# Gated delta recurrence on eight cores: VectorE's solve buffers placed in a PSUM bank, and one copy for both turned error groups

### What is the reference?

```python
def step(S, ins):
    qt, kt, vt, at, bt = ins
    err = jnp.einsum('bhvk,bhk->bhv', S, kt) - vt
    Sn = at[..., None] * S - bt[..., None, None] * err[..., None] * kt[:, :, None, :]
    ot = jnp.einsum('bhvk,bhk->bhv', Sn, qt)
    return (Sn, ot)
```

### What was edited?

X (terms and right sides) and ERR (errors) become views of PSUM bank 3, which no other engine uses in the recurrence; VectorE clears X itself. Y goes: the second half of the solve uses the first half's rows of X again. EFK goes: the effects are multiplied in place, in PSUM. The two turned groups and the effects now share bank 1; the effects are laid out with key and query parts as the outer dimension. ScalarE copies both turned groups with one instruction of 256 elements, after both transposes. Semaphore counts follow.

```diff
-        DOT_FIRST, DOT_SECOND, W_BANK, EFF_BANK, GRAM_BANK, STATE_BANK = (0, 4), 1, 2, 2, 5, 6
-        EFF_AT = P
+DOT_FIRST, DOT_SECOND, W_BANK, SOLVE_BANK, GRAM_BANK, STATE_BANK = (0, 4), 1, 2, 3, 5, 6
+EFF_AT = GN * P
...
-        X = cut(NP * C * (HALF + 1)).rearrange("p (n t c) -> p n t c", n=NP, t=C)
-        Y = cut(NP * HALF * (HALF + 1)).rearrange("p (n t c) -> p n t c", n=NP, t=HALF)
-        ERR = cut(2 * NP * C).rearrange("p (u n t) -> p u n t", u=2, n=NP)
-        EFK = cut(NP * C).rearrange("p (n t) -> p n t", n=NP)
+        TERMS = NP * HALF * (HALF + 1)
+        X = PS[:, SOLVE_BANK, 0:2 * TERMS].rearrange("p (f n t c) -> p f n t c", f=2, n=NP, t=HALF)
+        ERR = PS[:, SOLVE_BANK, 2 * TERMS:2 * TERMS + NP * C].rearrange("p (n t) -> p n t", n=NP)
...
@@ ScalarE
             def errors_turned(m):
-                for g in range(GN):
-                    wait(act, errors_turned_ready, GN * m + g + 1)
-                    wait(act, effects_ready, m)
-                    wait(act, state_change_ready, 2 * (m // NB - 1))
-                    nc.scalar.activation(WT[:, m // NB % 2, g], PS[:, W_BANK + g, 0:P], ACT.Copy).then_inc(errors_turned_kept, 1)
+                wait(act, errors_turned_ready, m + 1)
+                wait(act, effects_ready, m)
+                wait(act, state_change_ready, 2 * (m // NB - 1))
+                nc.scalar.activation(WT[:, m // NB % 2].rearrange("p g v -> p (g v)"), PS[:, W_BANK, 0:GN * P],
+                                     ACT.Copy).then_inc(errors_turned_kept, 1)
...
@@ TensorE, effects
                 wait(pe, errors_ready, m)
+                wait(pe, errors_turned_kept, m)
...
-                    wait(pe, errors_turned_kept, GN * (m - 1) + g + 1)
...
@@ TensorE, errors_turned
+                wait(pe, errors_turned_kept, m)
                 for g in range(GN):
-                    wait(pe, errors_turned_kept, GN * (m - 1) + g + 1)
-                    nc.tensor.transpose(PS[:, W_BANK + g, 0:P], W[:, o % 2, g].rearrange("p s h -> p (s h)"),
-                                        ident[:, :]).then_inc(errors_turned_ready, 1)
+                    ins = nc.tensor.transpose(PS[:, W_BANK, g * P:(g + 1) * P], W[:, o % 2, g].rearrange("p s h -> p (s h)"),
+                                              ident[:, :])
+                ins.then_inc(errors_turned_ready, 1)
...
-                    me.did(nc.vector.tensor_tensor(out=EFK.rearrange("p (g h) t -> p g h t", g=GN), in0=eff[:, :, 0, :, 0:C],
-                                                   in1=pre[:, :, :, 0:C], op=ALU.mult))
+                    me.did(nc.vector.tensor_tensor(out=eff[:, 0, :, 0:C], in0=eff[:, 0, :, 0:C], in1=pre[:, :, 0:C], op=ALU.mult))
...
-                    nc.vector.tensor_tensor(out=X[:, :, :, HALF], in0=RK[:, u], in1=EFK, op=ALU.add).then_inc(right_side_ready, 1)
+                    nc.vector.tensor_tensor(out=right_side, in0=RK[:, u].rearrange("p n (f t) -> p n f t", f=2),
+                                            in1=eff[:, 0, :, 0:C].rearrange("p n (f t) -> p n f t", f=2),
+                                            op=ALU.add).then_inc(right_side_ready, 1)
...
-                me.did(by_errors(X[:, :, 1:HALF, 0:HALF], m, 0, 0, 0, HALF - 1, X[:, :, 0:HALF, HALF]))
+                me.did(by_errors(X[:, 0, :, 1:HALF, 0:HALF], m, 0, 0, 0, HALF - 1, X[:, 0, :, :, HALF]))
...
-                me.did(nc.vector.tensor_reduce(ERR[:, u, :, 0:HALF], X[:, :, 0:HALF], AX_X, ALU.add))
+                me.did(nc.vector.tensor_reduce(ERR[:, :, 0:HALF], X[:, 0], AX_X, ALU.add))
...
-                me.did(by_errors(X[:, :, HALF:C, 0:HALF], m, 0, 0, HALF - 1, C - 1, ERR[:, u, :, 0:HALF]))
-                by_errors(XQ[:, u, :, :, 0:HALF], m, 0, 1, 0, C, ERR[:, u, :, 0:HALF])
+                me.did(by_errors(X[:, 1, :, :, 0:HALF], m, 0, 0, HALF - 1, C - 1, ERR[:, :, 0:HALF]))
+                by_errors(XQ[:, u, :, :, 0:HALF], m, 0, 1, 0, C, ERR[:, :, 0:HALF])
...
-                me.did(nc.vector.tensor_reduce(Y[:, :, :, HALF], X[:, :, HALF:C], AX_X, ALU.add))
+                me.did(nc.vector.tensor_reduce(X[:, 0, :, :, HALF], X[:, 1], AX_X, ALU.add))
...
-                me.did(by_errors(Y[:, :, 1:HALF, 0:HALF], m, HALF, 0, HALF, C - 1, Y[:, :, :, HALF]))
+                me.did(by_errors(X[:, 0, :, 1:HALF, 0:HALF], m, HALF, 0, HALF, C - 1, X[:, 0, :, :, HALF]))
...
-                me.did(nc.vector.tensor_reduce(ERR[:, u, :, HALF:C], Y, AX_X, ALU.add))
+                me.did(nc.vector.tensor_reduce(ERR[:, :, HALF:C], X[:, 0], AX_X, ALU.add))
...
             dve.wait_ge(decay_ready, H)
+            me.did(nc.vector.memset(X, 0.0))
```

More of the change, by code:

```diff
@@ L582, in _ @@
             me.did(nc.gpsimd.memset(Pre[:, :, :, :, 0:1], 1.0))
-            me.did(nc.gpsimd.memset(X, 0.0))
-            me.did(nc.gpsimd.memset(Y, 0.0))
             me.did(nc.gpsimd.memset(XQ, 0.0))
@@ L644, in rescale @@
                 o, i = m // NB, m % NB
-                wait(pool, errors_turned_ready, GN * m)
+                wait(pool, errors_turned_ready, m)
                 whole = Pre[:, o % 2, i, :, C].rearrange("p (g h) -> p g h", g=GN)
@@ L826, in clear_errors @@
             def clear_errors(o):
-                wait(act, errors_turned_ready, GN * NB * (o - 1))
+                wait(act, errors_turned_ready, NB * (o - 1))
                 nc.scalar.activation(W[:, o % 2].rearrange("p g s h -> p g (s h)"),
@@ L1141, in effects @@
                 wait(pe, errors_ready, m)
+                wait(pe, errors_turned_kept, m)
+                eff = PS[:, W_BANK, EFF_AT:EFF_AT + 2 * NP * (C + 1)].rearrange("p (y n t) -> p y n t", y=2, n=NP)
                 for g in range(GN):
-                    wait(pe, errors_turned_kept, GN * (m - 1) + g + 1)
[L1144 to L1147, removed]
+                    ins = nc.tensor.matmul(eff[:, :, HG * g:HG * (g + 1)], WT[:, o % 2, g], GM[:, o % 2, g, :, :, c0:c0 + C + 1],
+                                           start=True, stop=True)
                 ins.then_inc(effects_ready, 1)
@@ L1171, in errors_by_keys @@
                 wait(pe, keys_turned_kept, o)
-                wait(pe, errors_turned_kept, GN * NB * o)
+                wait(pe, errors_turned_kept, NB * o)
                 for w in range(2):
@@ L1696, in outputs @@
                 if part == 0:
-                    me.did(by_errors(XQ[:, u, :, HALF:C, HALF + 2:QL], m, HALF, 1, HALF, C, ERR[:, u, :, HALF:C]))
+                    me.did(by_errors(XQ[:, u, :, HALF:C, HALF + 2:QL], m, HALF, 1, HALF, C, ERR[:, :, HALF:C]))
                 if part == 1:
@@ L1709, in solve @@
                 o, i, u = m // NB, m % NB, m % 2
-                eff = PS[:, EFF_BANK, EFF_AT:EFF_AT + 2 * NP * (C + 1)].rearrange("p (g y h t) -> p g y h t", g=GN, y=2, h=HG)
-                pre = Pre[:, o % 2, i].rearrange("p (g h) t -> p g h t", g=GN)
+                eff = PS[:, W_BANK, EFF_AT:EFF_AT + 2 * NP * (C + 1)].rearrange("p (y n t) -> p y n t", y=2, n=NP)
+                pre = Pre[:, o % 2, i]
+                right_side = X[:, :, :, :, HALF].rearrange("p f n t -> p n f t")
                 if m > 0:
@@ L1713, in solve @@
                     dve.wait_ge(effects_ready, m)
-                    me.did(nc.vector.tensor_tensor(out=EFK.rearrange("p (g h) t -> p g h t", g=GN), in0=eff[:, :, 0, :, 0:C],
-                                                   in1=pre[:, :, :, 0:C], op=ALU.mult))
-                    nc.vector.tensor_tensor(out=XQ[:, u, :, :, HALF + 1].rearrange("p (g h) t -> p g h t", g=GN),
-                                            in0=eff[:, :, 1, :, 1:C + 1], in1=pre[:, :, :, 1:C + 1], op=ALU.mult)
+                    me.did(nc.vector.tensor_tensor(out=eff[:, 0, :, 0:C], in0=eff[:, 0, :, 0:C], in1=pre[:, :, 0:C], op=ALU.mult))
@@ L1718, in solve @@
+                    nc.vector.tensor_tensor(out=XQ[:, u, :, :, HALF + 1], in0=eff[:, 1, :, 1:C + 1], in1=pre[:, :, 1:C + 1],
+                                            op=ALU.mult)
                     dve.wait_ge(state_keys_ready, m)
                     me.settle()
-                    nc.vector.tensor_tensor(out=X[:, :, :, HALF], in0=RK[:, u], in1=EFK, op=ALU.add).then_inc(right_side_ready, 1)
+                    nc.vector.tensor_tensor(out=right_side, in0=RK[:, u].rearrange("p n (f t) -> p n f t", f=2),
+                                            in1=eff[:, 0, :, 0:C].rearrange("p n (f t) -> p n f t", f=2),
+                                            op=ALU.add).then_inc(right_side_ready, 1)
@@ L1721, in solve @@
                     outputs(m - 1, 2)
                 else:
-                    nc.vector.tensor_scalar(X[:, :, :, HALF], VO[:, :, 0:C], -1.0, None, ALU.mult).then_inc(right_side_ready, 1)
+                    nc.vector.tensor_scalar(right_side, VO[:, :, 0:C].rearrange("p n (f t) -> p n f t", f=2), -1.0, None,
+                                            ALU.mult).then_inc(right_side_ready, 1)
                 dve.wait_ge(inverse_ready, m + 1)
```

(4 more changed lines are left out.)

### What does the profiler show before the change?

The page is one execution under the profiler, slowest core; times in us unless marked ns, Lnnn a source line. Parts: engine busy times, 40 slices in busy tenths (PEclk is TensorE's granted clock), DMA queues, the critical chain, the costliest instruction groups (busy, mean ns, idle before and its releaser), DMA issues.

```text
span 764.0 us, 12315 instructions; the slowest of 8 cores (758.3 to 764.0 us)
## 1 busy us (share of the span) xinstructions
PE 630.1 (82%) x3740; PEld 421.2 (55%) x3744; DVE 548.6 (72%) x1534; ACT 329.9 (43%) x863; POOL 380.0 (50%) x926
## 2 busy tenths in 40 slices
PE   3899868888888888888888885978677699889997
PEld 0333447666776766777667774336355344655333
DVE  6598287999899999999999998544659515574111
ACT  0667613544455445454454441432551475162211
POOL 6022177788788988889888895005007070200000
PEclk9899988998999999999999997898867889899999
DMA  3122500000000000000000000515200000353520
GB/s 86 41 62 67 134 1 1 2 0 1 2 1 1 2 1 2 1 1 2 1 1 2 1 1 1 144 50 187 69 1 1 2 11 2 111 199 124 172 77 8
DMA packets 12641, 30.05 MB, mean 39 GB/s; under 512 B 2544, under 2 KB 9328, under 8 KB 10272
## 3 DMA queue, kind: packets, MB, share of 16 engines
q1 hardware_dynamic: 12576, 29.26, 12.3%
HBM read 29.13 MB, written 0.13 MB: 38 GB/s over the span
## 4 chain that ended last, share of the span: by engine, by line
PE 35%; DVE 20%; POOL 20%; issue 10%; ACT 4%; POOLq 0%; DVEq 0%; ACTq 0%
POOL scratch L463 6%; DVE scratch L1689 5%; PE PS L1554 4%; PE PS L1123 4%; PE PS L1133 3%; PE PS L1442 2%; DVE scratch L1929 2%; PE PS L1298 2%; PE PS L1533 2%; PE PS L1144 2%; PE PS L1487 2%; PE PS L1344 1%; DVE scratch L1677 1%; PE PS L1430 1%; POOL scratch L611 1%
## 5 line engine op out<-in xcount | busy, mean ns | idle before, releaser
L1689 DVE TENSOR_TENSOR scratch<-scratch 128x96 f32<-128x96 f32 (+2 forms) x320 | 132.4, 431 | 4.5 <-POOL scratch L618 0.6
L1123 PE MATMUL PS<-scratch 128*128 128x128 f32 x512 | 72.3, 295 | 3.1 <-DVE scratch L1683 2.3
L1123 PEld LDWEIGHTS PS<-scratch 128*128 128x128 f32 x512 | 70.3, 213 | 5.3 <-issue 2.5
L810 ACT ACTIVATE scratch<-PS 128x128 f32<-128x128 f32 x126 | 28.3, 275 | 96.8 <-PE PS L1157 96.8
L1072 PE MATMUL PS<-xT,scratch 128*128 128x512 f32 x128 | 60.7, 622 | 3.5 <-ACT betaT L754 2.1
L463 POOL TENSOR_TENSOR scratch<-scratch,A 128x192 f32<-128x192 f32 (+2 forms) x90 | 61.2, 680 | 4.7
L1144 PE MATMUL PS<-scratch 128*128 128x72 f32 x252 | 41.7, 288 | 21.6 <-ACT scratch L810 21.6
L1661 DVE SCALAR_TENSOR_TENSOR scratch<-PS,cw,scratch 128x511 f32<-128x511 f32 (+2 forms) x72 | 48.5, 742 | 13.9 <-ACT scratch L774 13.6
L1144 PEld LDWEIGHTS PS<-scratch 128*128 128x128 f32 x252 | 34.2, 197 | 35.4 <-issue 35.4
L1157 PE MATMUL PS<-ident,scratch 128*128 128x128 f32 x126 | 27.1, 298 | 30.8 <-DVE scratch L1747 30.8
L1133 PE MATMUL PS<-scratch 128*128 128x128 f32 x256 | 46.4, 338 | 6.4 <-POOL scratch L602 6.4
(11 more groups left out here) (281 smaller groups left out, 1615.1 us busy)
## 6 DMA issues: line engine op xcount, KB each, us to landing
scratch<-w_gate_up SPq DMA_DIRECT2D x10, 1024.0 KB, 9.6
scratch<-w_qkva SPq DMA_DIRECT2D x32, 128.0 KB, 2.2
kept<-w_gate_up SPq DMA_DIRECT2D x4, 1024.0 KB, 7.2
scratch<-w_down SPq DMA_DIRECT2D x10, 128.0 KB, 8.1
kept<-w_o SPq DMA_DIRECT2D x1, 1024.0 KB, 10.0
kept<-slots SPq DMA_DIRECT2D x1, 1024.0 KB, 5.1
KQ<-w_gate_up SPq DMA_DIRECT2D x1, 1024.0 KB, 6.1
VO<-w_gate_up SPq DMA_DIRECT2D x1, 1024.0 KB, 4.9
```

The costliest lines, as they stand in the source:

```text
L1123: ins = nc.tensor.matmul(PS[:, DOT_FIRST[m % 2], s * 2 * NP * C:(s + 1) * 2 * NP * C].rearrange("p (a t) -> p a t", t=C), pick[:, s, :], o ...
L1689: return nc.vector.tensor_tensor(out=out, in0=N[m % 3][:, s0:s0 + HALF, y, :, t0:t1].rearrange("p s n t -> p n t s"), in1=err.unsqueeze(2) ...
```

### What were the times without the change?

| | us |
|---|---|
| Median of 3 runs (766.36 to 767.97) | 767.94 |
| Span of the profiled execution, slowest core | 764.0 |
| Spans of the eight cores | 758.3 to 764.0 |
| Busy: TensorE matmul / VectorE / GpSimd / ScalarE | 630.1 / 548.6 / 380.0 / 329.9 |

### Did it help?

The kernel needs nearly the same time, 0.26% less.

Over 20 runs each on one chip the changed kernel took 766.84 us (median) and the kernel before 768.34 us: a ratio of 0.9974, 95% interval 0.9963 to 0.9984. It is faster by a quarter of a per cent; 743 us, 3% less, had been forecast. Medians are over all runs; ratios and their intervals leave out executions in a slower state, in which the cores of a die ran longer at a lower granted clock. (The text above the diff calls the bank that the turned groups and the effects share bank 1; by the constants in the diff it is bank 2. Bank 3, now VectorE's, held the second turned group before.)

A forecast was written before the change was run, and what follows sets the result against it. VectorE was taken to bound the recurrence: about 0.75 us saved a block, less 0.3 us for the longer loop and about 0.05 us, net 0.4 us times 64, 25 us, giving 743 us (728 to 760 in 8 cases of 10).

The forecast's parts named there:

- the single copy to cost 0.35 us a block: Turning loop: copy waits for both transposes, 0.3 us more a block, plus about 0.05 us because covering work shrinks.
- VectorE saves 0.75 us a block: VectorE's solve: PSUM operands save 0.27 + 0.19 us on products of 96 and 256 elements, about 0.3 us elsewhere.
- the 0.3 us estimated for the rest: VectorE's solve: two products of 128 elements, the right side and the weighting of errors together save 0.3 us a block.
- Whatever VectorE saves shows: Recurrence: VectorE bounds it, so its savings shorten the time if the TensorE and ScalarE loop, and GpSimd, keep up.
- The longer loop costs 0.3 us: Turning loop: both groups turned before one copy of 256 elements; 0.3 us more a block, with nothing hiding it.
- The reductions are unchanged: VectorE's reductions in each block: taken to cost the same after the change.
- The way to the other side: VectorE's PSUM writes cost what operands save, leaving 64 times 0.3 us of longer loop: 787 us; slower given 0.09.
- GpSimd must follow: GpSimd beside the recurrence: it waited 2 us per four-block chunk for VectorE, more than 4 times 0.4 us, so keeps up.

### Why the prediction missed

The solve in PSUM was to save VectorE 0.75 us a block, 48 us in 64 blocks, and the single copy to cost 0.35 us a block, 22 us. The saving is the step that failed: VectorE lost 0.25 us of work a block. The single copy cost somewhat less than forecast, and took most of that back.

**The main cause.** Two halves nearly cancel. The single copy waits for both transposes and for 256 elements, and this loop, from weighted errors to the next block's effects, holds VectorE up in every block: between 160 and 450 us it waited for the effects 48 times in 48 blocks, 17.3 us, where before it waited 10 times, 10.5 us. With each turned group copied by its own ScalarE instruction, as before, and the solve in PSUM, the kernel took 761.2 us where the whole change took 775.8 us on the same chip and the kernel before 779.3 us. (That kernel left out a share of the outputs: its last product of a block read a constant, at 0.17 us more.) With the single copy alone, the solve in SBUF, the kernel got 1.7% slower. So on that chip the solve in PSUM is worth some 18 us, and the single copy costs about 15 of them, 0.23 us a block. That the sum still came out on the forecast side owes more to luck than to the working: where the 1.5 us were gained is not shown, as in the two profiled executions the recurrence was 1.5 us longer after the change (mean of the cores). The two halves cannot be had apart without care: the bank given to VectorE is the one that held the second turned group. The Trainium skill (PSUM — Partial Sum Buffer, PSUM bank collisions raise a hardware error) states that two engines must not use one bank at the same time; by that, a copy cannot begin while TensorE turns the second group into the same bank. No run here shows what would happen.

**"VectorE saves 0.75 us a block": the term that was mis-sized.** VectorE's busy time fell from 548.6 to 532.7 us, 0.25 us a block. The prediction priced the products at 158 ns plus 1.03 ns an element, taken from PSUM instructions with other access patterns; the two of 96 elements and the one of 256 were to give 0.46 us. Measured, 96 elements cost 328 ns and 256 cost 597, where 257 and 422 were forecast: 0.14 us. Of the 0.3 us estimated for the rest, the right side (336 to 230 ns) and the weighting of errors (342 to 273 ns) gave 0.18 us, and the two products of 128 elements nothing (384 ns before, 389 and 375 ns after). Reading consecutive addresses in place of every 128th element, which makes the values wrong, gave 257 and 415 ns: the stride paced the products, not the place of the second operand. The Trainium skill (SBUF — State Buffer, Door 1: The DMA port swizzle) says that an SBUF access that crosses into another 16-byte line pays; the strided products, 512 bytes from element to element, agree, at 71 ns for 96 elements. What PSUM did take away is waiting for GpSimd: in the timeline of the kernel before, the same product of 96 elements took 0.32 us in the last block of a chunk and 0.62 us beside GpSimd's work on the decays:

```profile
267.00 0.32 DVE L1689 TENSOR_TENSOR scratch<-scratch 128x96 f32<-128x96 f32 x1
...
272.25 0.62 DVE L1689 TENSOR_TENSOR scratch<-scratch 128x96 f32<-128x96 f32 x1
```

so the solve gained 0.30 and 0.34 us in two blocks of four, nothing in the other two, 0.16 us on the mean. GpSimd gained as well, from 380.0 to 342.8 us busy. The Trainium skill (SBUF — State Buffer, SBUF: two separate sides) describes the lock: a VectorE instruction with two SBUF inputs and a GpSimd instruction that reads SBUF hold one pair of ports in turn. Both engines' numbers agree.

**"Whatever VectorE saves shows": failed in one block of four.** The first block of a chunk took 5.77 to 5.78 us before in every full chunk but the first, a sign of another pace: TensorE, which there works without a pause from the effects to the next transposes, on the state and the dots. After the change, from the timeline:

```profile
270.95 1.99 PE L1172 MATMUL PS<-scratch 128*128 128x128 f32 x16
272.78 1.96 PE L1182 MATMUL PS<-KQ,scratch 128*128 128x66 f32 x16
274.57 1.11 PE L1130 MATMUL PS<-scratch 128*128 128x128 f32 x8
275.51 0.38 PE L1153 MATMUL PS<-ident,scratch 128*128 128x128 f32 x2
276.46 0.64 PE L1142 MATMUL PS<-scratch 128*128 128x72 f32 x4 [0.57 <-ACT scratch L806]
```

From one block's effects at 270.47 us to the next at 276.46 that is the whole 5.99 us. With the products reading consecutive addresses its solve fell from 3.45 to 3.01 us and the block stayed at 5.99 us.

**"The longer loop costs 0.3 us": right in kind, 0.21 us in size**, in the first and the last block, where nothing hid it, as forecast.

**"The reductions are unchanged": nearly.** Those now from and into PSUM took 323 to 331 ns in place of 307 to 317, about 0.05 us a block. The way to the other side, that writing to PSUM costs what the operands save, did not come: the multiplication of the effects took 233 ns into PSUM and 224 ns into SBUF.

**"GpSimd must follow": it did**, and waited 33.8 us for VectorE in place of 22.8.

**Not foreseen: TensorE's clock.** After the change the third block took 5.4 us with the granted clock at 1.00 and 5.95 to 6.52 us where it fell, to 0.50 in the chunk that was read closely, after pauses for the errors and the copy. Over the eight cores of a trace it fell in 11 to 15 of 16 third blocks before the change, in 7 to 11 after it, in 4 to 8 with two copies and the solve in PSUM, and in 5 to 8 with the single copy alone (there in some first blocks as well). So the single copy by itself does not bring the falls; what does was not isolated. Of the 0.83 us that a chunk lost to the single copy, 0.32 us lie in this block, where the longer loop and the clock act together.

### What carries over to other kernels?

Price an instruction from a row with the same access pattern, not from one with the same operand memory: look for its shortest time in a quiet stretch first, for a move to PSUM took away only what lay above that. When a loop goes round several engines, merging two instructions into one saves busy time and lengthens the loop by what the first no longer does early. Blocks that take the same time to a hundredth in every round, while the engine under study varies, are paced by something else.

### What did the hardware show unexpectedly?

- A strided SBUF read cost VectorE's products 1.28 to 1.44 times the time of a consecutive one (328 against 257 ns for 96 elements, 597 against 415 for 256).
- Writing results to PSUM cost next to nothing: the multiplication of the effects took 233 ns into PSUM and 224 ns into SBUF.
- Eight matmuls took 2.08 us with the granted clock at 0.50 and 1.16 us at 1.00, and one such fall stretched a block by about 1 us.
